# Passage from the first layer's attention to its expert tiles: narrow products in place of transposes, joint quotients, another order of the work

### What does this kernel compute?

```python
# layer 0, x normalised to xn; T = 1024 tokens, 2 batches, D = 128, H = 16 heads of DK = 8, E = 8 experts
def _L0_attn_ref(x, p, splat_log_scales, splat_amplitudes, Wv, Wo):          # S = 64 splats
    gauss = splat_amplitudes * jnp.exp(-0.5 * d2 / (scales * scales))
    attn = jnp.einsum('bis,bjs->bij', gauss, gauss)
    attn = attn / (jnp.sum(attn, axis=-1, keepdims=True) + EPS)
    v = jnp.einsum('btd,de->bte', x, Wv)
    return jnp.einsum('btd,de->bte', jnp.einsum('bij,bjd->bid', attn, v), Wo)

def _msa(x, w_qkv, w_proj):
    attn = jax.nn.softmax(jnp.einsum('bhnd,bhmd->bhnm', q, k) * (1.0 / np.sqrt(DK)), axis=-1)
    y = jnp.einsum('bhnm,bhmd->bhnd', attn, v)
    return y.transpose(0, 2, 1, 3).reshape(b, n, d) @ w_proj

def _moe_mlp(xf, gate_w, gate_b, w1, w2):
    one_hot = jax.nn.one_hot(jnp.argmax(xf @ gate_w + gate_b, axis=-1), E)
    h = jax.nn.gelu(jnp.einsum('td,edh->teh', xf, w1), approximate=True)
    return jnp.einsum('te,ted->td', one_hot, jnp.einsum('teh,ehd->ted', h, w2))

x = x + _msa(_layernorm(xn, ln1_w, ln1_b), w_qkv, w_proj)
x = x + _moe_mlp(_layernorm(x, ln2_w, ln2_b), gate_w, gate_b, w1, w2)
```

### What was edited?

Each token tile is now turned by four f32 products with the 36 columns of the identity that are needed, in place of four transposes of 128 columns; two or three tiles share a PSUM bank (`Y_BATCH`), and VectorE divides them with one reciprocal and one multiplication for each bank. The first batch's turns begin two attention steps sooner; its gate ends two steps sooner. The last two steps now hold the turns of the second batch's tiles 8 to 11, the first batch's counts and the turn back of tiles 8 to 11 (`k == 10` and `k == 11`). Behind the attention the order on TensorE is new, with the turns of `gauss` between the second batch's products and the splat sums before and behind its counts; ScalarE's order follows. Banks are dealt anew.

```diff
@@ -102,7 +102,10 @@
 MOE0 = E * EWB
 SC, MX, MXN, YB = 0, 4, 3, 7
 LEAD_MX, LEAD_MXN, LEAD_R = 4, 4, 52
-YT_BANK, PROJ_BANK, MSA_BANK, GATE_BANK, COUNT_BANK = (6, 4, 6, 7), (5, 6, 2, 3), (4, 6, 7, 1), (5, 6), (4, 7)
+Y_BATCH = ((0, 3, 4), (3, 6, 5), (6, 8, 6), (8, 10, 5), (10, 12, 6), (12, 14, 0), (14, 16, 1))
+YT_BANK, PROJ_BANK, MSA_BANK, GATE_BANK, COUNT_BANK = (4, 5, 5, 6), (6, 4, 2, 3), (5, 6, 0, 1), (4, 2), (4, 5)
+GAUSS_BANK, SUM_BANK = 7, (6, 7)
+FIRST_BATCH = (HALVES - 1) * MT - 4
...
@@ -1029,24 +1032,33 @@
                         .then_inc(sem("scores_taken"), 1)
                 if n and k % MT == 0:
                     take_y(n // MT - 1)
-        take_y(GROUPS * QH - 1)
-
-        for c in range(QH, NCH):
+
+        def take_yT(c):
+
             act.wait_ge(sem("yT_in_psum"), c + 1)
             act.activation(hT[:, c * CH:(c + 1) * CH], ps[:, YT_BANK[c], :], ACT.Copy).then_inc(sem("yT_ready"), 1)
 
-
-        act.activation(warm[:], eps[:], ACT.Sqrt)
-        for c in range(QH, NCH):
+        def take_msaT(c):
+
             act.wait_ge(sem("msaT_in_psum"), c + 1)
             act.activation(hT[:, c * CH:(c + 1) * CH], ps[:, MSA_BANK[c], :], ACT.Copy).then_inc(sem("msaT_ready"), 1)
+
+        def take_gauss(c):
+
+            act.wait_ge(sem("gauss_in_psum"), c + 1)
+            act.activation(gauss[:, 8 * c:8 * c + 8, :], ps[:, GAUSS_BANK, :].rearrange("p (n s) -> p n s", s=S),
+                           ACT.Copy).then_inc(sem("gauss_ready"), 1)
+
+        take_yT(2)
+        take_y(GROUPS * QH - 1)
+        take_yT(3)
+        take_gauss(0)
+
+        act.activation(warm[:], eps[:], ACT.Sqrt)
+        take_msaT(2)
+        take_gauss(1)
+        take_msaT(3)
         second_half_norm(tmp_tok, moe_tok)
-
-
-        for c in range(2):
-            act.wait_ge(sem("gauss_in_psum"), c + 1)
-            act.activation(gauss[:, 8 * c:8 * c + 8, :], ps[:, 4 + c, :].rearrange("p (n s) -> p n s", s=S),
-                           ACT.Copy).then_inc(sem("gauss_ready"), 1)
...
@@ -1350,26 +1362,32 @@
             pe.wait_ge(sem("ring_taken"), turn_place(HALVES - 1) + 1)
             pe.wait_ge(sem("w_in"), 6 * 16)
             pe.wait_ge(sem("gate_sums_ready"), 1)
-            pe.matmul(ps[:, 6, 0:2 * E], ones[:], gate_wb[:], start=True, stop=True) \
+            pe.matmul(ps[:, 6, CH - 2 * E:CH], ones[:], gate_wb[:], start=True, stop=True) \
                 .then_inc(sem("gate_sums_in_psum"), 1)
 
-        def turn_y(lo, hi):
-
+        def turn_y(i):
+
+            lo, hi, bank = Y_BATCH[i]
+            if i < 3:
+                pe.wait_ge(sem("y_taken"), NG * QH)
+                pe.wait_ge(sem("ring_taken"), turn_place(HALVES - 1) + (1 if i == 2 else 0))
+            elif i < 5:
+                pe.wait_ge(sem("y_taken"), GROUPS * QH - 1)
+                pe.wait_ge(sem("msaT_ready"), QH)
+            else:
+                pe.wait_ge(sem("y_taken"), GROUPS * QH)
+                pe.wait_ge(sem("scores_taken"), GROUPS * STEPS * 2)
             for t in range(lo, hi):
-                if t == 2:
-                    pe.wait_ge(sem("gate_sums_ready"), 2)
-                if t == 0:
-                    pe.wait_ge(sem("y_taken"), NG * QH)
-                back = 3 if t < MT else 4
-                if t % MT >= back:
-                    pe.wait_ge(sem("quotients"), t - back + 1)
                 for g in range(NG):
-                    m = pe.transpose(ps[:, y_bank(t), g * P:(g + 1) * P], Yraw[g][:, t * P:(t + 1) * P], ident[:])
-                m.then_inc(sem("y_tok_in_psum"), 1)
+                    at = ((t - lo) * NG + g) * HG * (DK + 1)
+                    m = pe.matmul(ps[:, bank, at:at + HG * (DK + 1)].rearrange("p (h r) -> p h r", r=DK + 1),
+                                  Yraw[g][:, t * P:(t + 1) * P],
+                                  ident[:].rearrange("p (h r) -> p h r", r=32)[:, :, 0:DK + 1], start=True, stop=True)
+            m.then_inc(sem("y_tok_in_psum"), 1)
 
         def turn_quotients(c):
 
-            pe.wait_ge(sem("quotients"), max(4 * c + 4, MT if c else 6))
+            pe.wait_ge(sem("quotients"), y_batches(4 * c + 4))
             for t in range(4 * c, 4 * c + 4):
                 m = pe.transpose(ps[:, YT_BANK[c], (t % 4) * P:(t % 4 + 1) * P], tmp_tok[:, t, :], ident[:])
             m.then_inc(sem("yT_in_psum"), 1)
@@ -1377,7 +1395,9 @@
         def project_y(c):
 
             pe.wait_ge(sem("yT_ready"), c + 1)
-            pe.wait_ge(sem("quotients"), MT if c < QH else NT)
+            if c == 0:
+                pe.wait_ge(sem("gate_sums_ready"), 2)
+                pe.wait_ge(sem("quotients"), y_batches(MT))
             for t in range(4 * c, 4 * c + 4):
                 m = pe.matmul(ps[:, PROJ_BANK[c], (t % 4) * D:(t % 4 + 1) * D], hT[:, t * P:(t + 1) * P], wproj[:],
                               start=True, stop=True)
...
             pe.wait_ge(sem("chosen"), RUN[tag] if tag == "m1" else lo // MT + 1)
+            if tag == "m0" and lo:
+                pe.wait_ge(sem("yT_ready"), QH + 1)
...
@@ -1414,12 +1436,12 @@
         def first_batch(k):
 
             if k == 0:
+                turn_y(0)
+            elif k == 1:
+                turn_y(1)
+            elif k == 2:
                 sum_gate()
-                turn_y(0, 2)
-            elif k == 1:
-                turn_y(2, 5)
-            elif k == 2:
-                turn_y(5, MT)
+                turn_y(2)
             elif k in (3, 4):
                 turn_quotients(k - 3)
             elif k in (5, 6):
@@ -1431,6 +1453,12 @@
                 gate(0)
             elif k == 9:
                 gate(1)
+            elif k == 10:
+                turn_y(3)
+                turn_y(4)
+            elif k == 11:
+                route_counts("m0", COUNT_BANK[0], 0, MT)
+                turn_quotients(2)
 
...
-                first_batch(n - (HALVES - 1) * MT + 2)
-
-
-        pe.wait_ge(sem("y_taken"), GROUPS * QH)
-        pe.wait_ge(sem("scores_taken"), GROUPS * STEPS * 2)
-        turn_y(MT, NT)
-        route_counts("m0", COUNT_BANK[0], 0, MT)
-        for c in range(QH, NCH):
-            turn_quotients(c)
-        for c in range(QH, NCH):
-            project_y(c)
+                first_batch(n - FIRST_BATCH)
+
+
+        def turn_gauss(c):
+
+            if c == 0:
+                pe.wait_ge(sem("y_taken"), GROUPS * QH)
+                pe.wait_ge(sem("gaussT_ready"), NCH)
+            else:
+                pe.wait_ge(sem("gauss_ready"), c)
+            for t in range(8 * c, 8 * c + 8):
+                m = pe.transpose(ps[:, GAUSS_BANK, (t % 8) * S:(t % 8 + 1) * S], gaussT[:, t * P:(t + 1) * P],
+                                 ident[0:S, 0:S])
+            m.then_inc(sem("gauss_in_psum"), 1)
+
+        def splat_sums(lo, hi):
+
+            for n in range(lo, hi):
+                b, t = divmod(n, MT)
+                if t == 0:
+                    pe.wait_ge(sem("gauss_ready"), b + 1 if b == 0 else 2)
+                    if b == 0:
+                        pe.wait_ge(sem("yT_ready"), NCH)
+                m = pe.matmul(ps[:, SUM_BANK[b], 0:S], xn_tok[:, n, :], gauss[:, n, :], start=t == 0, stop=t == MT - 1)
+                if t == MT - 1:
+                    m.then_inc(sem("splat_products"), 1)
+
+        turn_y(5)
+        turn_y(6)
+        project_y(2)
+        turn_quotients(3)
+        turn_gauss(0)
+        project_y(3)
         turn_msa(2)
+        turn_gauss(1)
         turn_msa(3)
         gate(2)
         gate(3)
-
-        pe.wait_ge(sem("slots_ready"), 1)
-        for t in range(NT):
-            if t % 4 == 0:
-                pe.wait_ge(sem("gaussT_ready"), t // 4 + 1)
-            m = pe.transpose(ps[:, 4 + t // 8, (t % 8) * S:(t % 8 + 1) * S], gaussT[:, t * P:(t + 1) * P],
-                             ident[0:S, 0:S])
-            if t % 8 == 7:
-                m.then_inc(sem("gauss_in_psum"), 1)
+        splat_sums(0, 4)
         route_counts("m0", COUNT_BANK[1], MT, MT)
-
-
-        for b in range(B):
-            pe.wait_ge(sem("gauss_ready"), b + 1)
-            for t in range(MT):
-                n = b * MT + t
-                m = pe.matmul(ps[:, b, 0:S], xn_tok[:, n, :], gauss[:, n, :], start=t == 0, stop=t == MT - 1)
-            m.then_inc(sem("splat_products"), 1)
+        splat_sums(4, NT)
...
@@ -1866,32 +1902,36 @@
         dve.tensor_scalar(gate_wb[:, 0:E], gate_w[:], lncol["L0_ffn_ln2_w"][:], None, ALU.mult)
         dve.tensor_scalar(gate_wb[:, E:2 * E], gate_w[:], lncol["L0_ffn_ln2_b"][:], None, ALU.mult) \
             .then_inc(sem("gate_sums_ready"), 1)
-        max_rows(HALVES - 1)
-        dve.wait_ge(sem("gate_sums_in_psum"), 1)
-        dve.tensor_copy(gate_sums[:, 0:E], ps[:, 6, 0:E])
-        dve.tensor_tensor(gate_sums[:, E:2 * E], ps[:, 6, E:2 * E], gate_b[:], ALU.add).then_inc(sem("gate_sums_ready"), 1)
-        dve.wait_ge(sem("gate_sums_ready"), 2)
         dve.wait_ge(sem("vg_ready"), GROUPS)
         dve.wait_ge(sem("xn_ready"), NCH)
 
```

(70 more changed lines are left out.)

### What does the profiler show before the change?

How to read it: one execution, slowest core, us unless ns; L and a number is a source line. 1 busy time by engine, 2 the same in 40 slices (tenths; PEclk the granted TensorE clock), 3 DMA queues, 4 the chain that set the end, 5 groups by cost and what they waited for, 6 DMA issues and landing times.

```text
span 988.7 us, 21855 instructions
## 1 busy us (share of the span) xinstructions
PE 899.5 (91%) x7985; PEld 451.9 (46%) x7985; DVE 809.3 (82%) x1733; ACT 616.8 (62%) x936; POOL 454.8 (46%) x722
## 2 busy tenths in 40 slices
PE   4879999999999999987987899999999999997983
PEld 2312222222222223477974455555555555553973
DVE  6588999999999997474735888899899998996576
ACT  7656777777777777631355566565666656564941
POOL 3033000100001002343541499997878778786594
PEclk9578999999999999976998999999999999998997
DMA  3334821020212000152227111100000000001113
GB/s 89 100 90 115 144 80 53 23 73 6 70 33 75 2 2 3 38 162 55 65 77 221 34 36 35 36 29 27 25 26 27 24 27 24 27 19 34 39 41 104
DMA packets 71148, 54.12 MB, mean 55 GB/s; under 512 B 8931, under 2 KB 65235, under 8 KB 71043
## 3 DMA queue, kind: packets, MB, share of 16 engines
q1 hardware_dynamic: 67971, 47.25, 17.7%
q0 software_dynamic: 3072, 5.48, 1.8%
HBM read 38.73 MB, written 13.69 MB: 53 GB/s over the span
## 4 chain that ended last, share of the span: by engine, by line
PE 67%; DVE 11%; POOL 10%; issue 6%; ACT 3%; DMA 1%; POOLq 1%; SPq 1%; DVEq 0%; ACTq 0%
PE ps L1320 13%; PE ps L1303 11%; PE ps L1685 9%; PE ps L1270 8%; PE ps L1648 8%; PE ps L1661 3%; PE ps L1636 3%; DVE mx_halves L1846 2%; PE ps L1669 2%; PE ps L1522 2%; PE ps L1532 2%; POOL arena L830 1%; DVE z_and_den L2218 1%; POOL arena L812 1%; DVE key_max L2181 1%
## 5 line engine op out<-in xcount | busy, mean ns | idle before, releaser
L1846 DVE TENSOR_REDUCE mx_halves<-ps 128x1 f32<-128x512 f32 x512 | 328.6, 686 | 24.1 <-PE ps L1270 20.7
L1027 ACT ACTIVATE arena<-ps 128x1024 f32<-128x1024 f32 x256 | 248.1, 1021 | 96.0 <-PE ps L1303 96.0
L2181 DVE TENSOR_REDUCE key_max<-ps 128x64 f32<-128x1024 f32 x128 | 156.5, 1224 | 26.1 <-PE ps L1648 18.6
L1320 PE MATMUL ps<-arena 128*32 128x512 f32 x1024 | 137.2, 608 | 0.0
L1153 ACT ACTIVATE arena<-ps 128x1024 f32<-128x1024 f32 x128 | 131.1, 1024 | 9.7 <-PE ps L1669 7.8
L1303 PE MATMUL ps<-arena 123*128 123x512 bf16 x512 | 135.3, 387 | 0.1
L1648 PE MATMUL ps<-arena 64*128 64x256 f32 x1024 | 132.0, 377 | 1.1 <-POOL arena L812 1.0
L1162 ACT ACTIVATE xnT_and_red<-ps 128x256 f32<-128x256 f32 x128 | 49.2, 384 | 130.5 <-DVE xnT_and_red L2210 130.5
L731 POOL CAST max_parts<-neg_max 128x16 bf16<-128x16 f32 x16 | 3.1, 193 | 268.5 <-DVE neg_max L1835 268.5
L1270 PE MATMUL ps<-arena 48*128 48x512 bf16 x512 | 103.0, 403 | 12.8 <-DVE mx_halves L1846 10.8
L1648 PEld LDWEIGHTS ps<-arena 64*128 64x128 f32 x1024 | 97.7, 187 | 10.2 <-ACT arena L1145 2.4
(11 more groups left out here) (322 smaller groups left out, 1323.9 us busy)
## 6 DMA issues: line engine op xcount, KB each, us to landing
arena<-v_padded SPq DMA_DIRECT2D x128, 64.0 KB
arena<-in_L_ffn_w SPq DMA_DIRECT2D x2, 2048.0 KB, 9.0
arena<-in_L_ffn_w SPq DMA_DIRECT2D x16, 256.0 KB, 6.7
m_tokens_sorted<-xnT_and_red SPq DMA_DIRECT2D x2, 1548.0 KB, 16.2
arena<-m_tokens_sorted SPq DMA_DIRECT2D x48, 64.5 KB, 1.9
arena<-q_parts SPq DMA_DIRECT2D x32, 96.0 KB
arena<-q_parts SPq DMA_DIRECT2D x80, 32.0 KB
arena<-k_parts SPq DMA_DIRECT2D x24, 96.0 KB
```

The costliest lines, as they stand in the source:

```text
L1027: act.activation(probs[:, k % 2, 2 * pair:2 * pair + 2, :], ps[:, 2 * pair:2 * pair + 2, :], ACT.Exp, scale=SCALE) \
L1320: mm = pe.matmul(ps[32 * h:32 * h + 32, YB, :], Vg[:, G % RING, m, h, :], probs[:, n % 2, h, :], start=m == 0, stop=m == MT - 1)
L1846: dve.tensor_reduce(mxh[:, X % 2, i % 2, i // 2:i // 2 + 1], ps[:, ring_bank(r), :], AX, ALU.max, negate=True).then_inc(sem("ring_taken"), 1)
L2181: dve.tensor_reduce(cmax[:, n % 2].rearrange("p (g s) -> p g s", s=TB), ps[:, t:t + 2, :].rearrange("p a (g s j) -> p (a g) s j", s=TB, j= ...
```

### How long did it take before?

| | before |
|---|---|
| median of 3 runs | 990.76 us (987.20 to 991.19) |
| profiled execution: time, span | 990.46 us, 988.7 us |
| busy: PE, DVE, ACT, POOL | 899.5, 809.3, 616.8, 454.8 us |
| PE busy, 390 to 400 us, 400 to 410 us | 10.00 us, 10.00 us |
| PE busy, 420 to 430 us, 450 to 460 us | 6.96 us, 4.95 us |
| granted TensorE clock by 10 us from 410 us on | 1.00, 1.00, 0.61, 0.50, 0.50, 0.85 |
| landing of a sorted tile's load, median | 1.9 us |

### Did it help?

The edit cost 0.53% of the run time.

| | before | changed |
|---|---|---|
| median of 16 runs each | 987.65 us | 992.73 us |
| ratio, 95% interval | | 1.0053 (1.0039 to 1.0067) |
| profiled execution: span | 988.7 us | 994.0 us |

What follows compares the result with a forecast made beforehand. TensorE's gapless chain in the last attention steps and the 38.4 us passage to the first expert tile were taken to bound it: 34 + 9 = 43 us, some 4.5 us slower, so 995 us, range 987.5 to 999.

Steps and rivals of the forecast that it cites:

- A narrow product costs twice a transpose: On TensorE, an f32 product even with eight columns takes 0.25 us in two passes, a transpose 0.12 us.
- The attention would end about 9 us later: Last attention steps: first batch's turns add 4.1 us, four early tiles 4.0 us, their turn back 0.6 us, plus counts.
- 34 us from the last copy of Y to the first expert tile: Behind the attention: 20 us to the second batch's slots, 12 us to the load's issue, about 2 us to its landing.
- the sorted rows' load: Behind the second batch's slots: scatters and wait stay, 12 us to the load's issue and about 2 us to its landing.
- the splat sums would leave the chain: Behind the attention: the sums go, but exchanges and the last product, 7.26 us at low clock, end about as late.
- The second batch's early turns are 4 us added: Last attention steps: turning four early tiles adds 16 x 0.25 = 4.0 us to TensorE's gapless chain.
- 43 us in place of 38.4 us: Passage to the first expert tile: 34 + 9 = 43 us against 38.4 us, some 4.5 us slower.
- The way to the other side: Turns at transposes' pace, products behind the attention at full clock: passage 4 us sooner, 987 us; chance of faster 0.14.

### Why the kernel became slower, and where the prediction was right and wrong

The main cause is the narrow turn: each tile of the attention's output Y is turned by four f32 products with 36 columns of the identity in place of four transposes of 128 columns. A product costs TensorE 0.23 us, a transpose 0.12 us; the trace shows two weight loads and two matmul instructions for each product and one of each for a transpose. It costs this where TensorE sets the pace, in the last attention steps and behind them. With the transposes, their banks and their quotient steps put back and the rest of the change kept, the kernel took 0.9963 of the time before (0.9944 to 0.9982), in place of 1.0053: the turns with what belongs to them cost about 9 us, and the rest of the change gains 3.6 us. With the products alone put into the kernel before it became 1.22% slower, with neither the new banks nor the joint quotients nor the new order in it.

In the traces, from VectorE's last step for the attention's maxima, which no kernel changes, to the first expert tile, putting the transposes back saves 9.15 us. Of these 4.76 us lie in the attention steps, up to ScalarE's last copy of Y out of PSUM, and 1.79 us in the turns of the last four tiles behind it (3.76 against 1.97 us). The other 2.60 us lie in the steps behind those turns, up to the second batch's slots (the tokens' places in the sorted order), which ran at the lower clock for longer with the products in: the two projections there took 1.47 and 2.00 us, and 0.89 and 1.16 us with the transposes. So most of the price is the product's own time, and some 2.6 us come by way of the clock.

The Trainium skill ("FP8 and Floating Point Precision", section TensorE Precision Notes) says that a true FP32 product takes four passes. The trace shows two matmul instructions for each product, 0.117 us apart; how many passes lie in one instruction, it does not show.

Point by point:

- *A narrow product costs twice a transpose, as it goes in two passes, and fewer columns save nothing.* The price was right: forecast 0.25 us, measured 0.23 us, against 0.12 us. What the trace shows of the two passes is two instructions.
- *The attention would end about 9 us later.* The mechanism was right, the size was 7.8 us, measured from VectorE's last step for the maxima to the last copy of Y (43.08 against 35.28 us). The turns added 7.40 - 3.84 = 3.6 us for the first batch and 3.69 us for the second, both a little below the forecast 4.1 and 4.0 us; the first batch's counts and the turn back of the four early tiles came to 0.82 us.
- *34 us from the last copy of Y to the first expert tile.* Measured 36.16 us. Of it, the second batch's slots came 20.90 us behind the copy where 20 was forecast, and the forecast let the sorted rows' load (12 + 2 us behind the slots) end the passage about level with the splat part. The splat part ended it, 15.26 us behind the slots, as its last product still ran at half clock (7.26 us). That the splat sums would leave the chain came true: in the kernel before 7.09 us of them stood on it, in the changed kernel none.

```profile
436.89 7.09 PE ps L1487 x32
```

- *The second batch's early turns are 4 us added.* They took 3.69 us, but this step set too little against them: the forecast let the early start bring the slots only 1.7 us nearer to the copy (20 in place of 21.7 us), and it earns more than it costs. With those turns, the counts and the turn back moved behind the attention again, the kernel took 1.0103 of the time before, 5 us more than with the change whole. In its trace it gained only 3.7 us in the attention and lost 7.6 us up to the slots.
- *43 us in place of 38.4 us, so 4.5 us slower, 995 us.* Measured 43.96 us by the same sum (7.8 + 36.16), 5.5 us more in the traces and 5.1 us in the medians; the errors of the two halves were opposite in sign (9 forecast and 7.8 measured, 34 and 36.16), so that the sum came this close is partly luck. The 995 us also started from a median of three runs, 990.76 us, where sixteen gave 987.65 us; 4.5 us on top of that are 992.2 us, and 992.73 us were measured.
- *The way to the other side, narrow turns at the pace of transposes and a nearly free early start, 987 us.* It did not come about, but with the transposes put back the passage ends 3.6 us sooner than before, and the kernel took 982.9 us where the kernel before took 987.21 us. The early start is not nearly free even then: the last copy of Y starts 3.0 us later than before, measured from VectorE's last step for the maxima.

What the forecast lacked is a term for the clock. It asked what the last splat product runs at, and otherwise had the clock only as a condition of its way to the other side. In the changed kernel the granted clock was at 0.50 by 432 us, with TensorE busy throughout, and this cost some 2.6 us, as said above: 1.42 us in the two projections, the rest, on balance, in the turns back and the turns of `gauss` around them. In the kernel before with the products alone it took more: the second batch's 32 products ran 12.85 us, where 32 at 0.23 us are 7.4 us, by that estimate 5.4 us less.

What makes the clock fall is not settled. It fell in every kernel here some microseconds behind the attention, and sooner with products than with transposes: 1.8 us after the start of the last copy of Y in the kernel before with narrow products and 13.9 us without them, 4.7 us in the changed kernel and 9.2 us in the same with the transposes put back. The Trainium skill ("TensorE: Matmul & The Clock Gate", Part 4: PE-mode transpose) says that transposes do not count as busy as products do; by that rule products should hold the clock longer, and both pairs of kernels show the reverse. The first pair also differs in TensorE's waits: from 420 to 430 us it was busy 6.96 of 10.00 us with transposes and without a gap with products. A run that changes only the clock was not made, nor one with the joint quotients alone, so their share is not shown; a transpose of the 36 columns alone was not tried.

### What carries over to other kernels?

Count a small f32 product by its weight loads and passes, not by its columns: in these traces one with 8, 36 or 128 columns costs 0.25, 0.23 and 0.27 us at full clock (1.00/4, 2.80/12, 1.09/4), and a transpose of 128 columns 0.12 us, so, as far as these traces go, a transpose should not be traded for a product to narrow it. Where one engine sets the pace on both sides of a boundary, moving work across the boundary can still pay if it opens a second chain early: here the turns, counts and turn back of four tiles, done in the attention steps, delayed the attention's end by 3.7 us and brought the slots behind it 7.6 us nearer. Try the parts of a change one by one, since a part that gains 3.6 us was hidden behind one that costs 9.

### What did the runs show of the hardware that was not expected?

The granted clock fell to 0.50 while TensorE was busy without a gap: in the kernel before with narrow products at about 418.8 us, 1.2 us into a run of products that directly followed the attention, and in the changed kernel at about 430.4 us. In the first of these a product's price rose from 0.23 us at full clock to 0.43 us (the 32 took 12.85 us; with the second batch's early start taken out of the changed kernel 32 alike took 8.23 us, as the clock fell only after 6.1 us of them). In the changed kernel the full clock came back at about 437.3 us, in a run of transposes and products with 8 columns, and fell again some 3 us later, as TensorE began to wait for VectorE's routing. The wait need not be the reason: in the kernel before with narrow products the full clock came back at about 435.9 us and fell again at about 439.3 us, with TensorE busy from 437 to 440 us.
